# Weight preparation moved into the attention's block, key ranges first, 71 expert tiles

**Profile.** One profiled execution on the slowest core, in us unless ns is written; L12 is line 12 of the kernel. 1 busy time (PEld: TensorE's weight loads), 2 busy tenths in 40 slices (PEclk: granted clock), 3 DMA queues, 4 the chain that ended last, 5 costly groups with the idle time before them and its releaser, 6 DMA issues. The chain is left out here.

```text
span 2182.8 us, 60639 instructions
## 1 busy us (share of the span) xinstructions
PE 1822.8 (84%) x24804; PEld 1263.3 (58%) x24804; DVE 1795.8 (82%) x2402; ACT 1346.1 (62%) x1944; POOL 970.5 (44%) x900
## 2 busy tenths in 40 slices
PE   1379998999989998999999898989996216999996
PEld 1247776666666666666666666667774102555553
DVE  4459989899999998999999999989988395666665
ACT  0347876777777777777777777778776332333332
POOL 0002553375256436534733653365334201676765
PEclk7679999999999999999999999999998557999998
DMA  2332331242233223313322332232221244566785
GB/s 87 94 87 51 88 109 34 82 111 80 65 93 104 77 77 92 101 48 89 105 80 65 100 92 75 75 96 78 56 58 32 92 146 138 177 199 220 244 265 169
DMA packets 152823, 225.40 MB, mean 103 GB/s; under 512 B 33861, under 2 KB 87109, under 8 KB 152545
## 3 DMA queue, kind: packets, MB, share of 16 engines
q1 hardware_dynamic: 130736, 166.89, 26.5%
q0 software_dynamic: 21808, 54.58, 8.1%
HBM read 131.37 MB, written 71.32 MB: 93 GB/s over the span
## 5 line engine op out<-in xcount | busy, mean ns | idle before, releaser
L764 DVE TENSOR_TENSOR a_p_low<-a_p 128x1024 f16<-128x1024 f32 (+1 forms) x896 | 1097.2, 1247 | 134.7 <-ACT a_p L642 125.7
L642 ACT ACTIVATE a_p<-ps_s 128x1024 f32<-128x1024 f32 (+1 forms) x896 | 862.1, 967 | 384.9 <-PE ps_s L493 377.5
L493 PE MATMUL ps_s<-a_q_stack,a_k_stack 96*128 96x512 f16 (+1 forms) x1664 | 515.9, 385 | 77.3 <-DMA a_k_stack<-a_k_parts 53.6
L604 PE MATMUL ps_o<-a_v,a_p 128*128 128x65 f16 (+1 forms) x6656 | 447.5, 194 | 19.6 <-ACT a_o_sums L668 9.5
L604 PE MATMUL ps_o<-a_v,a_p_low 128*128 128x65 f16 (+1 forms) x6656 | 447.7, 194 | 0.0
L526 PEld LDWEIGHTS ps_p<-wkv,a_ctx 128*128 128x128 f16 x4992 | 330.4, 99 | 165.7 <-DVE a_v L779 59.2
L526 PE MATMUL ps_p<-wkv,a_ctx 128*128 128x128 f16 x4992 | 379.3, 222 | 44.8 <-DVE a_v L779 44.5
L604 PEld LDWEIGHTS ps_o<-a_v,a_p 128*128 128x128 bf16 (+1 forms) x6656 | 352.1, 98 | 100.3 <-DVE a_p_low L764 24.5
L510 PE MATMUL ps_p<-a_ctx,wkv 128*128 128x384 f16 (+2 forms) x1536 | 349.1, 337 | 37.0 <-DVE a_ctx L402 34.3
L604 PEld LDWEIGHTS ps_o<-a_v,a_p_low 128*128 128x128 f16 (+1 forms) x6656 | 318.1, 98 | 0.0
L510 PEld LDWEIGHTS ps_p<-a_ctx,wkv 128*128 128x128 f16 x1536 | 148.4, 98 | 185.5 <-DVE a_ctx L402 31.0
(11 more groups left out here) (232 smaller groups left out, 2186.6 us busy)
## 6 DMA issues: line engine op xcount, KB each, us to landing
a_k_stack<-a_k_parts SPq DMA_DIRECT2D x384, 80.0 KB, 2.1
d_ys<-f_y SPq DMA_DIRECT2D x72, 256.0 KB
a_ctx_raw<-in_ctx_dram SPq DMA_DIRECT2D x64, 192.0 KB, 2.5
a_q_stack<-d_q_t SPq DMA_DIRECT2D x96, 128.0 KB, 3.5
a_xm<-in_x_dram SPq DMA_DIRECT2D x8, 1024.0 KB, 5.9
a_ctx_raw<-in_ctx_dram SPq DMA_DIRECT2D x32, 256.0 KB, 4.7
d_q_t<-a_q_parts SPq DMA_DIRECT2D x32, 256.0 KB, 2.7
d_q_full<-a_xm SPq DMA_DIRECT2D x32, 256.0 KB, 2.9
```

The costliest lines, as they stand in the source:

```text
L493: mm = pe.matmul(t["ps_s"][s % 2][0:r, n * N:(n + 1) * N], t["k_stack"][v % 2][0:TERMS * DH, j, kt * P:kt * P + r], t["q_stack"][v % 2][0: ...
L604: mm = pe.matmul(t["ps_o"][:, q * VC:(q + 1) * VC], part[0:r, n * N + q * P:n * N + (q + 1) * P], val, start=(g == 0 and n == 0 and low == ...
L642: act.activation(t["p"][s % NP][0:r, 0:len(tiles) * N], t["ps_s"][s % 2][0:r, 0:len(tiles) * N], ACT.Exp, scale=float(DH) ** -0.5 / WSCALE ...
L764: dve.tensor_tensor(t["p_low"][s % NP][0:r, 0:n], full, high, ALU.subtract).then_inc(lows, 1)
```

**Starting point.**

| what | value |
|---|---|
| time, median of 3 | 2186.44 us |
| the profiled execution's own time | 2184.58 us |
| its span | 2182.8 us |
| mean granted TensorE clock | 0.935 |
| TensorE busy | 1822.8 us (84%) |
| VectorE busy | 1795.8 us (82%) |
| ScalarE busy | 1346.1 us (62%) |
| GpSimd busy | 970.5 us (44%) |

**Reference program.**

```python
def _qdq(x):
    s = jnp.maximum(jnp.max(jnp.abs(x), axis=-1, keepdims=True) / 127.0, 1e-08)
    return jnp.clip(jnp.round(x / s), -127.0, 127.0) * s

def xattn(x, cond, wq, bq, wkv, bkv, wp, bp):
    q = _qdq(x) @ _qdq(wq).T + bq
    k, v = jnp.split(cond @ wkv.T + bkv, 2, axis=-1)
    # 16 heads of 32
    attn = softmax(einsum('bnhd,bmhd->bhnm', q, k) / sqrt(32))
    o = einsum('bhnm,bmhd->bnhd', attn, v)
    return _qdq(o) @ _qdq(wp).T + bp

x = x + xattn(layernorm(x), ctx_2048, wq, bq, wkv, bkv, wp, bp)
x = x + moe(layernorm(x), w_gate, wi_0, wi_1, wo)   # 8 experts of width 256, top 2
```

**Patch.**

`quantize_weight`, `split_kv_weight` and the phase of the small rows are gone; the same work stands in the attention's block, at slots of a run-up that is now 64 slots long. x, wq and wkv are loaded at its start from the SP queue, the first context range from GpSimd's queue, and the small rows from ScalarE's; `wp` is loaded behind the second context range. The high halves of wkv are made by ScalarE instead of VectorE. The first batch's token scales (`sx`) are spread over the partitions by TensorE instead of through DRAM. In each unit the order of the ranges is `JOB_ORDER` in place of k0 v0 k1 v1 k2 v2 k3 v3. Half of the first key stack is issued by GpSimd. For the first batch GpSimd instead of VectorE makes the low halves of the later context ranges. The four operations by head in `normalise` become one each, and TILES falls from 72 to 71.

```diff
-def quantize_weight(nc, k, tag, w, w_t, s_row=None, s_col=None):
...
-def split_kv_weight(nc, wkv_t, wkv):
...
+JOB_ORDER = [("k", 0), ("k", 1), ("v", 0), ("k", 2), ("v", 1), ("k", 3), ("v", 2), ("v", 3)]
+FIRST_ORDER = [("k", 0), ("k", 1), ("k", 2), ("v", 0), ("v", 1), ("k", 3), ("v", 2), ("v", 3)]
+FIRST_JOBS = [28, 31, 34, 37, 39, 43, 45, 47]
+FIRST_QUERIES = [29, 36, 38, 40]
+FIRST_CONTEXT = [10, 16, 26, 40]
...
-TILES = 72
-assert TILES * P >= B * N * TOPK + E * (P - 1)
+TILES = (B * N * TOPK + E * (P - 1)) // P
+assert B * N * TOPK % P == 0
...
-FIRST, END = -48, LAST + 48
+FIRST, END = -64, LAST + 48
...
-            new = [(kind, u, r) for r in range(4) for kind in "kv"]
+            new = [(kind, u, r) for kind, r in (JOB_ORDER if u else FIRST_ORDER)]
...
-            self.put("queries", v, 0, (v - 1) * SLOTS + 16 if v else -4)
+            self.put("queries", v, 0, (v - 1) * SLOTS + 16 if v else FIRST + 35)
+        for name, x in (("small", 5), ("wq_scale", 11), ("wq_ints", 19), ("wq_turn", 20), ("wq_copy", 27), ("sx_turn", 21),
+                        ("sx_copy", 26), ("kv_high_k", 17), ("kv_low_k", 25), ("kv_high_v", 30), ("kv_low_v", 33),
+                        ("wp_scale", 48), ("wp_ints", 50), ("wp_row", 50)):
+            self.put(name, 0, 0, FIRST + x)
+        for half in range(2):
+            self.put("wp_turn", 0, half, FIRST + 52 + half)
...
+        def stack_keys(eng, u, h, heads, landed):
+            wait_freed(eng, ("k", u, 2 + h))
+            a, e = STACK_CUTS[h], STACK_CUTS[h + 1]
+            for j in heads:
+                for s in range(TERMS):
+                    eng.dma_start(t["k_stack"][u % 2][s * DH:(s + 1) * DH, j, a:e],
+                                  t["k_parts"][j * DH:(j + 1) * DH, s % 2, a:e]).then_inc(landed, 16)
...
         @block.sync
                     sp.dma_start(t["xm"][:, :, :],
                                  t["x"][b * N:(b + 1) * N, :].rearrange("(t p) c -> p t c", p=P)).then_inc(q_in, 16)
+                    if b == 0:
+                        sp.dma_start(wq_raw[:, :, :], t["wq"].rearrange("(t p) c -> p t c", p=P)).then_inc(wq_in, 16)
+                        for part in range(2):
+                            for c in range(CC):
+                                sp.dma_start(kv_raw[c][:, part * C:(part + 1) * C],
+                                             t["wkv_t"][c * P:(c + 1) * P, part * C:(part + 1) * C]).then_inc(kv_in, 16)
                 for u, h in plan.at("stack", s):
-                    stack_keys(u, h)
+                    stack_keys(sp, u, h, range(HB) if u or h else range(HB // 2), keys_in[h][u % 2])
...
         @block.tensor
+                for _ in plan.at("sx_turn", s):
+                    pe.wait_ge(sx_cut, 1)
+                    for m in range(QT):
+                        mm = pe.matmul(t["ps_o"][:, m * P:(m + 1) * P], k["ones"][:, :], sx_diag[:, m, :], start=True,
+                                       stop=True)
+                    mm.then_inc(sx_turned, 1)
...
         @block.scalar
+            def split_high(part):
+                for c in range(CC):
+                    act.wait_ge(kv_in, 16 * (part * CC + c + 1))
+                    act.mul(t["wkv"][:, 0, c, part * C:(part + 1) * C], kv_raw[c][:, part * C:(part + 1) * C],
+                            WSCALE).then_inc(kv_high, 1)
...
         @block.vector
+            def weight_scale(n, raw, loaded, rounded):
+                dve.wait_ge(loaded, 16)
+                amax, scale, inv = t["w_amax"][:, n, :], t["w_scale"][:, n, :], t["w_inv"][:, n, :]
+                done(dve.tensor_reduce(amax, raw[:, :, :], AX.X, ALU.max, apply_absolute_value=True))
...
+                done(last)
+                dve.tensor_scalar(raw[:, :, :], raw[:, :, :], -QMAX, ROUND, ALU.max, ALU.add).then_inc(rounded, 1)
...
         @block.gpsimd
-                for j in range(HB):
-                    last = pool.tensor_tensor(heads[:, j], sums[:, j, :, 0:DH], sums[:, j, :, DH:2 * DH], ALU.add)
-                out_done(last)
+                out_done(pool.tensor_tensor(heads, sums[:, :, :, 0:DH], sums[:, :, :, DH:2 * DH], ALU.add))
...
+                for b, n in plan.at("context_load", s):
+                    if b == 0 and n < CC:
+                        load_context(pool, b, n, first_in)
+                for u, h in plan.at("stack", s):
+                    if u == 0 and h == 0:
+                        stack_keys(pool, u, h, range(HB // 2, HB), first_keys)
...
-                quantize_weight(nc, k, "wq_", wq, t["wq_t"], s_col=t["sq"])
-                quantize_weight(nc, k, "wp_", wp, t["wp_t"], s_row=t["sp_row"])
-                split_kv_weight(nc, wkv_t, t["wkv"])
                 attention(nc, k, t)
```

More of the change, by code:

```diff
@@ L378, in attention_pass, with high_of @@
         q_out = [sem(f"a_q_out{n}") for n in range(2)]
+        first_split = sem("a_first_split")
+        first_in, first_keys = [sem(f"a_first_in{n}") for n in range(CC)], sem("a_first_keys")
+        biases_in, rows_in, biases, gate_high, kv_in, kv_high, kv_low = (
+            sem("a_" + x) for x in ("biases_in", "rows_in", "biases", "gate_high", "kv_in", "kv_high", "kv_low"))
+        wq_in, wq_rounded, wq_ints, wq_turned, wq_copied, wp_in, wp_rounded, wp_ints, sx_cut, sx_turned, sx_made = (
+            sem("a_" + x) for x in ("wq_in", "wq_rounded", "wq_ints", "wq_turned", "wq_copied", "wp_in", "wp_rounded",
+                                    "wp_ints", "sx_cut", "sx_turned", "sx_made"))
+        kv_raw = t["p"]
+        wq_raw, wp_raw = t["o_full"]
+        sx_diag, wp_diag = (t["x_in"][n][:, :].rearrange("p (t n) -> p t n", t=QT) for n in range(2))
+        w_q = [[t["p_low"][2 * n + half][:, :].bitcast(BF16).rearrange("p (t c) -> p t c", t=2) for half in range(2)]
+               for n in range(2)]
+        wq_ps = t["ps_s"][0][:, :].bitcast(BF16).rearrange("p (c o) -> p c o", c=CC)
+        def high_of(kind, u, r):
+            return 8 * u + (JOB_ORDER if u else FIRST_ORDER).index((kind, r)) + 1
         def wait_matmuls(eng, job):
@@ L395, in token_rows, with wait_split, load_context, wait_keys @@
             return a[(b * QT + m) * P:(b * QT + m + 1) * P, :]
+        def wait_split(eng, count):
+            if count <= CC:
+                eng.wait_ge(first_split, count)
+            else:
+                eng.wait_ge(ctx_split, count - CC)
+        def load_context(eng, b, n, landed):
+            p = b * 4 * CC + n
+            r, c = n // CC, n % CC
+            a, e = KEY_CUTS[r], KEY_CUTS[r + 1]
+            if p >= NRAW:
+                wait_split(eng, p - NRAW + 1)
+            eng.dma_start(t["ctx_raw"][p % NRAW][:, 0:e - a],
+                          t["ctx_t"][b, c * P:(c + 1) * P, a:e]).then_inc(landed[p % NRAW], 16)
+        def stack_keys(eng, u, h, heads, landed):
[5 more added lines that the diff above has]
+                                  t["k_parts"][j * DH:(j + 1) * DH, s % 2, a:e]).then_inc(landed, 16)
+        def wait_keys(eng, u, h):
+            by_pool = TERMS * HB // 2 if u % 2 == 0 and h == 0 else 0
+            eng.wait_ge(keys_in[h][u % 2], 16 * (TERMS * HB * (u // 2 + 1) - by_pool))
+            if u == 0 and h == 0:
+                eng.wait_ge(first_keys, 16 * by_pool)
         def context_low(eng, b, n):
@@ L415, in load_queries @@
                                  .rearrange("(j d) n -> d j n", d=DH)).then_inc(queries_in[v % 2], 16)
-            def stack_keys(u, h):
-                wait_freed(sp, ("k", u, 2 + h))
-                a, e = STACK_CUTS[h], STACK_CUTS[h + 1]
-                for j in range(HB):
[L421 to L430, removed]
-                sp.dma_start(t["ctx_raw"][p % NRAW][:, 0:e - a],
-                             t["ctx_t"][b, c * P:(c + 1) * P, a:e]).then_inc(ctx_in[p % NRAW], 16)
             for s in range(FIRST, END):
@@ L445, in _ @@
                 for b, n in plan.at("context_load", s):
-                    load_context(b, n)
+                    if b or n >= CC:
+                        load_context(sp, b, n, ctx_in)
+                    if b == 0 and n == 2 * CC - 1:
+                        sp.dma_start(wp_raw[:, :, :], t["wp"].rearrange("(t p) c -> p t c", p=P)).then_inc(wp_in, 16)
                 for b, _ in plan.at("sx_store", s):
@@ L508, in project_keys @@
                     begin(job)
-                    pe.wait_ge(ctx_split, CC * (4 * (u // NBLK) + r + 1))
+                    if u == 0 and r == 0:
+                        pe.wait_ge(kv_low, CC)
+                    wait_split(pe, CC * (4 * (u // NBLK) + r + 1))
                 mm = pe.matmul(bank(job)[:, 0:e - a], t["wkv"][:, w_part, c, c0:c0 + P], t["ctx"][:, x_part, c, a:e],
@@ L523, in project_values @@
                     begin(job)
+                    if u == 0 and r == 0:
+                        pe.wait_ge(kv_low, 2 * CC)
                     if u == 0 and r == 3:
@@ L583, in project_queries @@
                 begin(job)
+                if b == 0 and kb == 0:
```

(165 more changed lines are left out.)

78 lines of the change are left out of this document (31 added, 47 removed).

**After the run.** Faster: a run takes 2.8% less time than it did.

The kernel after takes 2123.57 us (median of 4 runs, 2119.61 to 2123.96), the kernel before 2185.59 us (4 runs). The ratio is 0.9716, with a 95% interval of 0.9693 to 0.9738: about 62 us faster. The profiled execution took 2119.61 us, its span 2117.9 us.

A forecast was written before the change was run, and what follows sets the result against it. It took the start as a chain of waits and the steady part as capped by VectorE, with TensorE also nearly full. 2186 - 47 - 28 - 4.5 gave about 2107 us, range 2075 to 2138 eight times in ten.

The forecast's parts named there:

- The start: From the kernel's begin to the first score matmul: first score at about 88 us instead of 134.63 us, -47 us.
- the token scales' way through TensorE: In the attention's run-up: spreading sx by TensorE instead of through DRAM was worth about 10 us.
- added back: In the start: the weights' work now lies inside the run-up, and all first loads share the DMA engines.
- the preparation of the second quantized weight (`wp`): In the run-up: the whole of wp's work stands in program order ahead of the first score.
- VectorE's work on the weights: In the run-up: one weight roughly 11.33 us; both and the split some 25 us, partly in VectorE's idle time.
- The steady part: The long attention stretch, TensorE and VectorE nearly full: key ranges first would gain 28 us.
- Its first step: In the steady part: key ranges first finish the last range sooner, removing TensorE's 47.1 us wait for the key stack.
- the cap of 28 us: In the steady part: VectorE's own work limits the gain from key ranges first to 28 us.
- One tile fewer: In the expert part: 30 matmuls less, at 661 per 100 us of an always busy TensorE, about 4.5 us.
- The way to the other side: In attention units: values made last cost 3 us each, 32 units lose 96 us, about 2203 us; slower 0.03.

**Why the forecast held, and which terms were wrong.**

The kernel became about 62 us faster (ratio 0.9716) where 79 us were forecast, inside the forecast range. The main cause is that the weights are no longer prepared in phases of their own: the load of x goes out at 2.43 us in place of 57.82 us, the run-up from there to TensorE's first score matmul grows only from 76.8 to 88.3 us, and this first score starts 43.9 us sooner. With the new run-up alone, and the old order of the ranges, context loads, normalising operations and 72 tiles, the ratio was 0.9795, which is 45 us. Smaller moves inside the new run-up, such as ScalarE making the high halves of the key/value weight, were not run apart.

- **The start, forecast at 47 us, gave 44 us, in part by luck.** The forecast had the run-up begin some 50 us sooner and the token scales' way through TensorE save 10 us, and with its 47 us it thus added back 13 us. Measured were 55.4 us sooner, nothing for the scales, and 11.5 us added: a start that was counted too small and a gain that was not there nearly cancel. That the preparation of the second quantized weight (`wp`) stands in program order ahead of the first score held: VectorE works on it from 80.34 us, TensorE's first score follows at 90.78 us. VectorE's work on the weights, put at 25 us, took about 22 us. The 10 us were counted because VectorE had waited 10.41 us for the scales to come through DRAM. With the scales put through DRAM again in the otherwise new kernel the ratio was 0.971: the wait is worth nothing there, since the trip (store at 36.30 us, load at 44.71 us, first use at 49.69 us) runs beside the weights' work and the first key projection. A wait of the old schedule was priced as if the new one still had it. Nor is issuing the first loads at once a cause: with each load behind the one before, the ratio was 0.972.

- **The steady part, forecast at 28 us, was the wrong term: it gave 13.5 us.** Its first step held: key ranges first removed TensorE's wait for the key stack (47.1 us in 1400 us before, none after). The step that failed is that nothing else would take its place; TensorE's idle time in the 1400 us fell only from 115.6 to 102.4 us. The change also moved the next batch's context loads two slots later, for which the forecast had no term. This put one low half of the context (its second float16 part, which GpSimd makes) behind GpSimd's layernorm chain, 13 tiny operations for the output's layernorm; a load on the SP queue waited for that half, the query stores stood behind that load, and ScalarE waited for a store, 44.1 us in six waits, with VectorE's wait for ScalarE at 95.5 us after 97.1 us. With only the two slots undone the ratio fell to 0.9584, 29 us faster than the kernel after, so those two slots cost about twice what the steady part gained. With the layernorm chain moved behind that low half instead, it was 0.9619, and ScalarE's wait was gone too.

- **The order and the slots have to be counted together.** Undoing the order alone, with the context loads at the new slots, cost 16 us (ratio 0.979). With these loads at the old slots, the kernel with the new order (ratio 0.9584) stands 0.0211 of 2185.59 us, or 46 us, below the new run-up alone (0.9795); this holds the order, one tile fewer and the merged GpSimd operations together. Less the 6.8 us of the expert part, about 39 us are left for the order and the merged operations, which were not run apart. So the cap of 28 us that the forecast took from VectorE's own work was too low as well: with the two slots undone VectorE's idle time in 1400 us fell from 108.9 to 62.2 us. That the steady part still came out below 28 us is the two slots' doing.

- **One tile fewer, forecast at 4.5 us, gave 6.8 us** from the first expert matmul to the end. The rate is as read before, 661 matmuls in 100 us. The other 2 us are not the tile's for certain: with the new run-up and 72 tiles this part took 350.2 us (351.9 us in the kernel before), and in the six kernels with 71 tiles 343.5 to 345.2 us.

- **The way to the other side did not come.** The fear was that values made last would hold up each unit by 3 us, through the values or their PSUM banks. No wait of TensorE for the values themselves shows. Its waits for projection banks changed sides rather than went: behind the copies of values they fell from 44.5 to 16.2 us in the 1400 us, behind the copies of keys they rose from 2.8 to 28.0 us, together 47 us before and 44 us after.

**What to carry to other kernels.**

A wait in the profile is a price of that schedule only: before a term is given to removing it, ask what will run in that time in the new schedule. When a plan by slots is moved, look for every in-order queue that the moved item stands on, its engine and the DMA queue behind it, because the item two places behind may feed the engine that sets the pace. And look at the sum by units of work: an average wait that stays the same (97.1 and 95.5 us) hid three units of a batch that got faster and one that got slower.

**What the runs showed that was not expected.**

One tiny GpSimd operation, 128x4, usually 0.20 us, took 11.42 us in the kernel after. The timeline of GpSimd, then of VectorE, at that time:

```profile
1593.34 11.42 POOL L1033 TENSOR_TENSOR a_rstd_tmp<-a_rstd 128x4 f32<-128x4 f32 x1
1604.83 0.20 POOL L1034 TENSOR_TENSOR a_rstd_tmp<-a_rstd_tmp,a_var 128x4 f32<-128x4 f32 x1
```

```profile
1593.25 11.44 DVE L814 TENSOR_TENSOR a_p_low<-a_p 65x512 f16<-65x512 f32 x11
```

It lasted as long as eleven of VectorE's operations on two SBUF tensors that followed each other without a gap. Counted over the whole trace after, in the 192 operations of GpSimd's inverse roots: all 46 that started while such an operation of VectorE was running took over 0.4 us, and of 54 that met an idle VectorE none did. So a VectorE that is kept busier slows GpSimd: in the third batch the layernorm chain took 10.5 us after, with VectorE busy for 83% of it, where the chain of the same batch before took 4.6 us, with VectorE busy for 45%.

The Trainium skill, page "SBUF — State Buffer", section "Who interferes with whom", says: "A DVE instruction with two SBUF inputs contends with a GpSimd instruction that reads SBUF". By that, GpSimd's operations meet VectorE's low halves here, and the trace agrees (46 of 46). The 11.42 us add that here a run of eleven such instructions without a gap went by before GpSimd's one operation ended.

With all first loads in flight the row bp_row, issued at 5.27 us, held VectorE until 20.38 us; with the loads in turn, issued at 5.07 us, it held VectorE until 10.11 us. Here the small load that gates an engine paid some 10 us for the large ones beside it, though the two kernels' times cannot be told apart.
